# Paired slot tiles, a scatter that adds weighed rows, and another front in a fused AdaLN and mixture-of-experts kernel

## What was changed

- The 38 slot tiles become 16 pairs and 6 singles, 22 steps. A pair belongs to one expert; its projections have the weights as stationary operand and 256 slots streaming, so that the hidden values lie with features on partitions and are not turned. A single works as every tile did before.
- The split of the routed experts' weights into a high and a low part is no longer made ahead of the loop, half of it on GpSimd. ScalarE and VectorE make it in the loop, for one step at a time, two steps ahead, in two staging buffers.
- A row gathered for a slot carries its token's two weights. The finished rows are weighed when they leave PSUM, and the scatter adds them to one row per token (`compute_op=ALU.add`), a buffer that starts as a copy of x. Each step's scatters wait until those of the step before have landed. One row per token is read back.
- In front, the demodulation goes into the weights first, and the modulated rows come straight from 16 products of 135 columns, the router's logits among them. Nine more warming products follow the first 26.
- Eleven shared units stand before the loop, five behind it. The hidden buffer has four places instead of two.

```diff
 WARM_UP = 26
+STAY_WARM = 9
+SLOT_RING = 8
+Y_RING = 5
+GATHER_LEAD = 4
...
+    SLOT_TILES = (PAIRS + E * (P - 1)) // P
+    SINGLES = (E - 1) // 2 * 2
+    PAIR_TILES = (SLOT_TILES - SINGLES) // 2
+    ROUTED = PAIR_TILES + SINGLES
...
+    SINGLE_AT = [3, 7, 11, 15, 18, 21]
+    FRONT = 11
+    ITEMS = [("S", u) for u in range(FRONT)]
+    for r in range(ROUTED):
+        ITEMS.append(("T" if r in SINGLE_AT else "P", r))
+    ITEMS.extend(("S", u) for u in range(FRONT, BLOCKS * CHUNKS))
...
@block.gpsimd
+            def gather(j):
+                if j >= SLOT_RING:
+                    pool.wait_ge(xt_turned, WORK[j - SLOT_RING][0] + 1)
+                    pool.wait_ge(slot_weight_ready, j - SLOT_RING + 1)
+                m = WORK[j][2]
+                nc.gpsimd.indirect_dma_start(
+                    slot_in[:, j % SLOT_RING, :], None, mod_rows[:, :],
+                    bass.IndirectOffsetOnAxis(src_row[:, m:m + 1], 0)).then_inc(slot_loaded[j % SLOT_RING], 16)
+            def scatter(r):
+                pool.wait_ge(y_taken, r + 1)
+                if r >= 1:
+                    for n in range(len(TILES_OF[r - 1])):
+                        pool.wait_ge(y_scattered[(r - 1) % Y_RING][n], 16 * (uses(r - 1, n) + 1))
+                for n, m in enumerate(TILES_OF[r]):
+                    nc.gpsimd.indirect_dma_start(
+                        routed_rows[:, :], bass.IndirectOffsetOnAxis(dst_row[:, m:m + 1], 0),
+                        y_row[:, r % Y_RING * 2 + n, :], None, compute_op=ALU.add)\
+                        .then_inc(y_scattered[r % Y_RING][n], 16)
...
+            for r in range(ROUTED + GATHER_LEAD):
+                if r == GATHER_LEAD:
+                    pool.wait_ge(dst_ready, 1)
+                    pool.wait_ge(residual_in, 16 * 2)
+                if r < ROUTED:
+                    for n in range(len(TILES_OF[r])):
+                        gather(FIRST_WORK[r] + n)
+                if r >= GATHER_LEAD:
+                    scatter(r - GATHER_LEAD)
...
@block.tensor
+            def project_pair(i, r):
+                pe.wait_ge(stage_lo_ready, STAGE_PARTS * (r + 1))
+                pe.wait_ge(xt_lo_ready, r + 1)
+                w, k = staged[r % 2], r % 2
+                for half in range(2):
+                    h = FIRST[i] + half
+                    banks_free(h)
+                    for p_out, at, ready in ((p_gate, 0, gate_ready), (p_up, DFF, up_ready)):
+                        for c in range(2):
+                            cols = slice(at + (2 * half + c) * P, at + (2 * half + c + 1) * P)
+                            mm = three_products(p_out[h % 2][:, c * 2 * P:(c + 1) * 2 * P], w[:, HI, cols],
+                                                w[:, LO, cols], xt_hi[:, k, :], xt_lo[:, k, :])
+                        mm.then_inc(ready, 1)
...
+            def down_pair(i, r, e):
+                pe.wait_ge(hidden_ready, FIRST[i] + 2)
...
+                for n in range(2):
+                    for c in range(CHUNKS):
+                        h, at = (FIRST[i] + c // 2) % HIDDEN_RING, c % 2 * 2 * P + n * P
+                        mm = nc.tensor.matmul(p_y[:, n * H:(n + 1) * H], hidden[:, h, at:at + P],
+                                              wt_down[:, bass.ds(e, 1), c * H:(c + 1) * H],
+                                              start=c == 0, stop=c == CHUNKS - 1)
...
@block.scalar
+            def stage_high(r, e):
+                if r >= 2:
+                    act.wait_ge(up_ready, FIRST[routed(r - 2) + 1])
+                nc.scalar.activation(staged[r % 2][:, HI, :], raw[:, bass.ds(e, 1), :], ACT.Copy)\
+                    .then_inc(stage_hi_ready, 1)
...
@block.vector
+            def stage_low(r, e):
+                dve.wait_ge(stage_hi_ready, r + 1)
+                for part in range(STAGE_PARTS):
+                    cols = slice(part * DOWN // STAGE_PARTS, (part + 1) * DOWN // STAGE_PARTS)
+                    nc.vector.tensor_tensor(staged[r % 2][:, LO, cols], raw[:, bass.ds(e, 1), cols],
+                                            staged[r % 2][:, HI, cols].bitcast(F32), ALU.subtract)\
+                        .then_inc(stage_lo_ready, 1)
```

More of the change, by code:

```diff
@@ L171, in adaln_moe @@
         p_gate = [psum(f"p_gate{k}", [P, N]) for k in range(2)]
         p_up = [psum(f"p_up{k}", [P, N]) for k in range(2)]
-        p_ht = [psum(f"p_ht{k}", [P, N]) for k in range(2)]
+        p_x = psum("p_x", [P, N])
         p_y = psum("p_y", [P, N])
[L175 to L180, removed]
+        p_s = psum("p_s", [P, N])
@@ L187, in adaln_moe @@
         x_in = [sem(f"x_in{b}") for b in range(BLOCKS)]
-        weights_in = [sem(f"weights_in{i}") for i in range(E + 1)]
+        shared_in = sem("shared_in")
         shared_down_in = sem("shared_down_in")
+        raw_in = [sem(f"raw_in{i}") for i in range(E)]
         down_in = sem("down_in")
@@ L203, in adaln_moe @@
         d_summed = sem("d_summed")
+        d_inv_ready = sem("d_inv_ready")
+        d_spread = sem("d_spread")
         std_ready = sem("std_ready")
+        rw_scaled_ready = sem("rw_scaled_ready")
+        route_summed = sem("route_summed")
+        w_route_ready = sem("w_route_ready")
         w_mod_ready = sem("w_mod_ready")
-        mod_summed = sem("mod_summed")
-        mod_ready = sem("mod_ready")
+        rows_summed = sem("rows_summed")
+        rows_ready_a = sem("rows_ready_a")
+        rows_ready_v = sem("rows_ready_v")
+        rows_turned = sem("rows_turned")
         mod_hi_ready = sem("mod_hi_ready")
[L209 to L214, removed]
+        mod_lo_ready = sem("mod_lo_ready")
+        w_hi_ready = sem("w_hi_ready")
+        w_lo_ready = sem("w_lo_ready")
         shifted_ready = sem("shifted_ready")
@@ L272, in last_half, with shared_half, group_tiles, d_row_of @@
             return slice(TILES - (2 - half) * HALF, TILES - (1 - half) * HALF)
+        def shared_half(w, half):
+            return w.rearrange("p (k c) -> p k c", k=2)[:, :, half * 2 * P:(half + 1) * 2 * P]
+        def group_tiles(g):
+            return slice(g * GROUP, min((g + 1) * GROUP, TILES))
+        def d_row_of(i):
+            return p_spread[i // 2][:, i % 2 * H:(i % 2 + 1) * H]
+        def group_of_p(g):
+            n = min((g + 1) * GROUP, TILES) - g * GROUP
+            return p_rows[g][:, 0:n * W].rearrange("p (t c) -> p t c", c=W)
+        def rows_taken(engine, last_tile):
+            last = last_tile // GROUP
+            by_v = sum(g <= last for g in BY_VECTOR)
+            engine.wait_ge(rows_ready_a, last + 1 - by_v)
+            if by_v:
+                engine.wait_ge(rows_ready_v, by_v)
+        def hidden_free(engine, h):
+            i = max(i for i in range(len(ITEMS)) if FIRST[i] <= h)
+            kind, n = ITEMS[i]
+            if kind == "P":
+                engine.wait_ge(y_summed, n + 1)
+            elif kind == "T":
+                engine.wait_ge(ht_turned, SINGLE_AT.index(n) + 1)
+            elif n % CHUNKS == CHUNKS - 1:
+                engine.wait_ge(s_y_summed, n // CHUNKS + 1)
+            else:
+                engine.wait_ge(hidden_used, n - n // CHUNKS + 1)
         @block.sync
@@ L278, in _ @@
             for b in range(BLOCKS):
[L279 to L284, removed]
@@ L286, in _ @@
-            row_view = mod_rows.rearrange("(t p) h -> p t h", p=P)
[L288 to L305, removed]
+                sp.dma_start(x_sb[:, b * N:(b + 1) * N], x_t[:, b * N:(b + 1) * N]).then_inc(x_in[b], 16)
+                if b == 1:
+                    sp.dma_start(raw[:, SHARED, :], weights[:, SHARED, 0:DOWN]).then_inc(shared_in, 16)
@@ new lines, in _ @@
+            sp.dma_start(wt_down[:, SHARED, :], weights[:, SHARED, DOWN:RAW]).then_inc(shared_down_in, 16)
+            for e in range(E):
+                sp.dma_start(raw[:, e, :], weights[:, e, 0:DOWN]).then_inc(raw_in[e], 16)
+            row_view = mod_rows.rearrange("(t p) h -> p t h", p=P)
+            rows_taken(sp, TILES - 1)
+            sp.wait_ge(weights_ready, 1)
+            for first in range(0, TILES, TILES // 2):
+                tiles = slice(first, first + TILES // 2)
+                sp.dma_start(row_view[:, tiles, :], rows[:, tiles, 0:H + TOP_K]).then_inc(rows_stored, 16)
@@ new lines, in _ @@
+            sp.dma_start(routed_rows[0:TOKENS, :].rearrange("(p t) h -> p (t h)", p=P),
+                         x.rearrange("(p t) h -> p (t h)", p=P)).then_inc(residual_in, 16)
+            sp.dma_start(routed_rows[TOKENS:TOKENS + 2 * P, :], x[0:2 * P, :]).then_inc(residual_in, 16)
+            sp.dma_start(wt_down[:, 0:E, :], weights[:, 0:E, DOWN:RAW]).then_inc(down_in, 16)
+            for r in range(ROUTED, ROUTED + Y_RING):
+                for n in range(2):
+                    sp.wait_ge(y_scattered[r % Y_RING][n], 16 * uses(r, n))
@@ new lines, in _ @@
+            pe.wait_ge(d_inv_ready, 1)
+            for i in range(BATCH):
+                if i == 2:
+                    pe.wait_ge(rw_scaled_ready, 1)
```

(251 more changed lines are left out.)

796 lines of the change are left out of this document (375 added, 421 removed).

## What the kernel has to compute

```python
# modulation: x (8, 256, 128), y (8, 128), weight (128, 128)
ys = y * 128 ** -0.5
d = rsqrt(einsum('bi,io->bo', ys * ys, weight * weight) + 1e-8)
flat = (einsum('bsi,io->bso', x * ys[:, None, :], weight) * d[:, None, :]).reshape(-1, 128)
# feed-forward: DFF = 512, 7 routed experts, top 2
def swiglu(flat, gate_w, up_w, down_w):
    return silu(flat @ gate_w.T) * (flat @ up_w.T) @ down_w.T
out = swiglu(flat, shared_gate, shared_up, shared_down)
probs = softmax(flat @ router_w.T)
top_vals, top_idx = top_k(probs, 2)
top_vals = top_vals / (top_vals.sum(-1, keepdims=True) + 1e-9)
combine = sum(one_hot(top_idx, 7) * top_vals[..., None], axis=1)
for e in range(7):
    routed = routed + combine[:, e:e + 1] * swiglu(flat, gate[e], up[e], down[e])
return x + (out + routed).reshape(x.shape)
```

## Baseline

| what | value |
|---|---|
| median of 3 runs | 181.94 us (178.17 to 182.97) |
| profiled execution, time | 181.47 us |
| profiled execution, span | 179.7 us |
| TensorE matmul busy | 168.9 us, 94% |
| VectorE, ScalarE, GpSimd busy | 56%, 49%, 58% |
| first turned slot tile taken by ScalarE | 47.66 us |
| last hidden tile of the loop turned | from 154.82 us |
| busy of TensorE from 24 to 32 us, granted clock | 4.50 of 8.00 us, 0.96 |
| granted clock from 32 to 38 us | 0.50 |

### Profiler output for the unedited kernel

The page is one execution under the profiler, slowest core; times in us unless marked ns, Lnnn a source line. Parts: engine busy times, 40 slices in busy tenths (PEclk is TensorE's granted clock), DMA queues, the critical chain, the costliest instruction groups (busy, mean ns, idle before and its releaser), DMA issues.

```text
span 179.7 us, 3398 instructions
## 1 busy us (share of the span) xinstructions
PE 168.9 (94%) x1087; PEld 149.3 (83%) x1088; DVE 100.1 (56%) x240; ACT 88.7 (49%) x165; POOL 104.3 (58%) x113
## 2 busy tenths in 40 slices
PE   7699993899999999999999999999999999999982
PEld 6589792789879898898988889898988989988872
DVE  7949999956744444444444444444444444243784
ACT  8564773171255555555544555554555454515730
POOL 8539595072775667677666667666676442440530
PEclk9975699579999999999999999999999999999998
DMA  4999946700111111121111111111111301006942
GB/s 120 293 384 419 300 140 214 250 0 4 44 48 41 47 46 54 50 46 44 44 49 55 44 40 51 44 44 44 50 52 36 52 15 33 29 29 191 299 129 85
DMA packets 14363, 17.79 MB, mean 99 GB/s; under 512 B 1744, under 2 KB 10064, under 8 KB 14352
## 3 DMA queue, kind: packets, MB, share of 16 engines
q1 hardware_dynamic: 11920, 12.66, 22.2%
q0 software_dynamic: 2432, 4.99, 10.3%
HBM read 13.05 MB, written 4.59 MB: 98 GB/s over the span
## 4 chain that ended last, share of the span: by engine, by line
PE 72%; DVE 15%; DMA 6%; issue 2%; SPq 1%; POOLq 1%; ACT 1%; POOL 1%; DVEq 0%
PE p_y L541 18%; PE p_ht L534 9%; PE p_gate L525 5%; PE p_gate L527 5%; PE p_up L527 5%; PE p_up L525 5%; PE p_gate L526 5%; PE p_up L526 5%; DMA rows<-pair_rows 3%; PE p_x L519 3%; PE p_y L481 2%; DVE hidden L711 2%; PE p_ht L481 2%; PE p_up L415 1%; DMA pair_rows<-y_row,dst_row 1%
## 5 line engine op out<-in xcount | busy, mean ns | idle before, releaser
L379 POOL DMA_INDIRECT pair_rows<-y_row,dst_row x38 | 37.4, 984 | 30.3 <-DVE y_row L913 30.0
L373 POOL DMA_INDIRECT slot_in<-mod_rows,src_row x38 | 37.5, 988 | 14.6 <-issue 11.3
L906 DVE TENSOR_TENSOR hidden<-silu,p_up 128x512 f32<-128x512 f32 x38 | 26.2, 688 | 32.5 <-PE p_up L527 32.5
L541 PE MATMUL p_y<-wt_down,ht 128*128 x296 | 39.1, 275 | 0.0
L541 PEld LDWEIGHTS p_y<-wt_down,ht 128*128 128x128 f32 x296 | 36.0, 192 | 0.1
L656 ACT ACTIVATE ht<-p_ht 128x512 f32<-128x512 f32 x38 | 22.7, 597 | 20.3 <-PE p_ht L534 20.3
L652 ACT ACTIVATE silu<-p_gate 128x512 f32<-128x512 f32 x38 | 22.8, 600 | 16.7 <-PE p_gate L527 16.7
L358 POOL TENSOR_TENSOR wt<-raw,wt 128x512 fp32r<-128x512 f32 x12 | 16.1, 1368 | 14.3 <-ACT wt L615 14.3
L913 DVE COPY y_row<-p_y 128x128 f32<-128x128 f32 x37 | 10.8, 292 | 23.6 <-PE p_y L541 23.6
L534 PEld LDWEIGHTS p_ht<-ident,hidden 128*128 128x128 f32 x152 | 18.9, 140 | 4.9
L534 PE MATMUL p_ht<-ident,hidden 128*128 128x128 f32 x152 | 22.8, 272 | 0.0
(11 more groups left out here) (138 smaller groups left out, 278.2 us busy)
## 6 DMA issues: line engine op xcount, KB each, us to landing
raw<-weights SPq DMA_DIRECT2D x8, 512.0 KB, 9.7
mod<-x_t SPq DMA_DIRECT2D x4, 256.0 KB, 4.3
mod_rows<-rows SPq DMA_DIRECT2D x2, 512.0 KB, 3.5
wt_down<-weights SPq DMA_DIRECT2D x1, 1024.0 KB, 6.4
rows<-pair_rows SPq DMA_DIRECT2D x4, 256.0 KB, 5.2
pair_in<-pair_rows SPq DMA_DIRECT2D x4, 256.0 KB, 6.0
out<-acc SPq DMA_DIRECT2D x3, 256.0 KB, 3.5
slot_in<-mod_rows,src_row POOLq DMA_INDIRECT x38, 2.6
```

What stands on the lines that cost most here:

```text
L373: nc.gpsimd.indirect_dma_start(slot_in[:, n % RING, :], None, mod_rows[:, :], bass.IndirectOffsetOnAxis(src_row[:, n:n + 1], 0)).then_inc( ...
L379: nc.gpsimd.indirect_dma_start(pair_rows[:, :], bass.IndirectOffsetOnAxis(dst_row[:, n:n + 1], 0), y_row[:, n % RING, :], None).then_inc(y ...
L541: mm = nc.tensor.matmul(p_out[:, 0:H], ht[:, q % 2, c * P:(c + 1) * P], wt_down[:, bass.ds(e, 1), c * H:(c + 1) * H], start=c == 0, stop=c ...
L906: nc.vector.tensor_tensor(hidden[:, q % 2, :], silu[:, q % 2, :], p_up[q % 2][:, :], ALU.mult)\
```

## Forecast, written ahead of the run

TensorE's path summed to 47 + 95 + 18, 160 us of span and 162 us of time; GpSimd's queue, taken as the new limit and partly hidden, added 4 us: 166 us, range 157 to 178 us.

## On the chip

Slower: a run takes 8.3% more time than it did.

The changed kernel takes 194.36 us (192.77 to 197.44), the kernel before 180.91 us (178.17 to 182.97) beside it. The ratio is 1.083, with a 95% interval of 1.064 to 1.101: slower.

The account below looks back on a forecast made before the run.

Parts of the forecast that it names:

- one price for all indirect transfers: In GpSimd's queue in the loop: each indirect transfer holds it for about 1.3 us, four a pair, 5.1 us.
- The ordering: Each scatter-add waits until the one before has landed, priced at a plain scatter's 2.25 us; 4 us added for GpSimd's queue.
- The way named for the other side: Adding scatters land in about 4 us, not 2.25 us; 22 ordered ones add 38 us, time about 190 us; slower at 0.05.
- TensorE's path: Whole kernel by TensorE: 47 + 95 + 18, 160 us of span and 162 us of time.
- the 4.85 us that were summed: TensorE in the loop: a pair takes projections, two slot turns and two down projections, about 4.85 us against 5.66 us.
- 47 us were forecast: The front, now with eleven shared units in place of eight, should still end near 47 us.
- the read-back in the chain: After the last slot tile, half as many rows are read back: the 5.9 us landing should fall to about 4 us.
- The 18 us put down for the tail: After the last slot tile: about 18 us expected where 25 us stood, with three shared units of about 2.3 us fewer.

## Looking back

### Why the prediction was wrong

**The outcome and its cause.** The kernel was forecast at 166 us and took 194.36 us, slower than the kernel before by a ratio of 1.083. The main cause is the addition in the scatter. It raises GpSimd's time for one indirect scatter from about 1.0 us to 1.59 us, and GpSimd issues all 76 gathers and scatters in one queue. With the addition alone taken out of the changed kernel, which then leaves out the sum of a token's two choices, it took 169.51 us, faster than the kernel before (ratio 0.933).

**The step that failed: one price for all indirect transfers.** The prediction said that each of them holds GpSimd for about 1.3 us, four a pair, 5.1 us. That is right for a plain transfer: about 1.0 us and 0.30 us to the next. The adding scatter takes 1.59 and 0.30 us, so that a pair costs 6.5 us of GpSimd in the changed kernel's trace (84.38 to 90.90 us) against 4.85 us of TensorE. That GpSimd then set the pace shows when the waits for a landing are gone too: with adding scatters and no order the kernel took 181.42 us, and of the chain that ended last GpSimd was 44%, time in which the profile shows no wait, such as the gaps between its transfers, 24%, and TensorE 11%. GpSimd's lateness reached TensorE: gathers stand in the same queue behind the scatters, and TensorE waited for gathered rows 12 times, 8.4 us in all. The row that priced it was one of a plain scatter, and no row of the kernel before had an adding one; 0.6 us times 38, 23 us, was the missing term. The Trainium skill, page "DMA: Bandwidth & Descriptors", section "Anatomy of one DMA — SWDGE (gpsimd) path", puts most of a DMA's fixed cost into the receipt of the write and calls the generation of descriptors small. The traces here disagree for an adding indirect scatter: of 3.24 us from the start of its issue to its landing (from 169.16 us), GpSimd is held for 1.54 us. In a stream it is the 1.89 us per scatter on the issuing engine that counts, as the kernel without any order shows.

**A second cost that came with it: TensorE's clock.** After a wait of 0.93 us for gathered rows, 16 down products took 3.36 us (from 95.41 us), where the same took 1.95 us at 54.26 us. The mean granted clock from 95.4 to 98.4 us was 0.58, against 1.00 in the loop's first 13 us: a part of the stretch ran at the lower of the two levels, 1.2 GHz in place of 2.4 GHz. The same happened from 118.7 us (2.77 us) and 142.8 us (3.04 us). By these rows the three together cost 3.3 us for the down products alone, which is an estimate, and no run tells how much of it reached the end. The changed kernel with plain scatters and no order waited for no gather, and its granted clock over the whole span was 0.989, against 0.936.

**The ordering: right in kind, too small in size.** The prediction charged 4 us for GpSimd's queue and the wait of each scatter for the landing before. With every step free of that wait (a row for each pair of token and expert instead of each token) the changed kernel took 181.42 us, so the wait is worth 12.9 us. With plain scatters, as they were priced, the same step from order to no order is 8.2 us (169.51 less 161.31), so the term was about half of what even they cost. Of 12.3 us of waits for a landing, 7.3 us lie behind the loop, where no gathers fill them: there a pair of scatters follows the last in 5.84 us (167.32 to 173.16), 2.5 us of it waiting. The landing itself grew from a median of 2.3 us to 3.3 us, counted from the start of the issue, so that 0.6 us of this growth is the longer issue itself.

**The way named for the other side.** The strongest way to end slower, at about 190 us, was given the right culprit, the adding scatter, and the wrong main cost: a landing of about 4 us for each of 22 ordered steps. Its 190 us lay near the measured time by luck: the landing took 3.3 us, and GpSimd's time for the issue was not in the sum. With plain scatters and the order kept, the landing fell by 1.0 us but the waits for it only from 12.3 to 10.2 us, while GpSimd's busy time on scatters fell by 21.7 us and the kernel's time by 24.9 us. So the wait for the longer landing is the small part.

**What was right.** TensorE's path was forecast at 162 us. The changed kernel with plain scatters and no wait for a landing took 161.31 us, with TensorE busy 95% of the span and 73% of the chain. A pair takes the 4.85 us that were summed, and the loop starts at 46.7 us with eleven shared units done, for which 47 us were forecast. Splitting the experts' weights inside the loop did not hold it up: no wait of TensorE for them shows there. After the last scatter's landing 10 us follow where 18 us did, and the read-back in the chain lands in 3.2 us, for which 4 us were forecast. The 18 us put down for the tail are 25 us less three shared units of 2.3 us; the shorter read-back was named and not taken off. These gains show as 20.1 us against the kernel before, in a kernel that leaves out x and the second choice; what a correct way to add them would take of this was not tried. The addition and its ordering took 33 us (194.36 less 161.31) and left the kernel 13 us slower.

**The addition carried into the kernel before.** With nothing but adding scatters (and the copies of x that their rows start from) the kernel before took 189.88 us, 8.5 us more. Its step of the loop grew from 2.83 us, TensorE's, to 3.19 us, GpSimd's. There no step waits for the landing of the one before. This is the same cause in the other kernel, but not shown to be all of the loss: of the 10.5 us by which its profiled span grew, 5.5 us lie between the first and the last scatter, and what the added copies have to do with the rest is open.

### What to carry to other kernels

When a change speeds up the bound engine, price every other queue of the loop again, by its pace for one step: 6.5 us of GpSimd for 4.85 us of TensorE undoes a shorter step at once. Price an instruction in the form that it will have; a plain scatter says nothing sure about an adding one, and where no row has the new form, the range must be wide enough for a price that may differ. Here the accumulation moved into the DMA saved work on engines that had time to spare (VectorE was busy 56% and ScalarE 49% before) and billed the one that issues it, together with an order whose waits show when the work between runs out.

### What the runs showed of the hardware

- An indirect scatter of 128 rows of 512 bytes held GpSimd for 1.02 us plain and 1.59 us adding (means of 38 in the same kernel). Adding scatters in the kernel before had a mean of 1.584 us against 0.984 us.
- The software queue carried 2432 packets with plain and 6688 with adding scatters, in both kernels: 112 more for each adding one (4256 over 38). That the longer issue comes from these packets fits, and was not tried by itself.
- The median from the start of the issue to the landing rose from 2.3 us to 3.3 us, of which 0.6 us is the longer issue. In the kernel before with adding scatters the landing had a median of 6.9 us, without slowing GpSimd's pace of 3.19 us a step.
- Two indirect transfers in a row on GpSimd were never closer than a gap of 0.30 us in the stretches read here, with nothing to wait for.
- Where TensorE had waited 0.93 us for gathered rows, 16 down products took 3.36 us in place of 1.95 us, at a mean granted clock of 0.58 in place of 1.00.
